# NNUE-style forward pass: the kernel's end without flag or branch on SyncE and VectorE, the general path moved to ScalarE and GpSimd

## Chip, core, metric

One core of a Trainium2 chip. The metric is the device time of one execution in microseconds, the median over runs. Engines: PE is TensorE, DVE VectorE, ACT ScalarE, POOL GpSimd, SP SyncE.

## What is computed

For 1024 rows, two sparse 0/1 feature matrices of 1024 x 5128 are multiplied by one weight table, mixed by side, clipped and passed through three small layers:

```python
w = w_in @ W_ft + b_ft                      # 1024 x 5128 by 5128 x 128
b = b_in @ W_ft + b_ft
l0 = us * concatenate([w, b]) + them * concatenate([b, w])
l0 = clip(l0, 0, 1)
l1 = clip(l0 @ W1 + b1, 0, 1)               # 256 -> 32
l2 = clip(l1 @ W2 + b2, 0, 1)               # 32 -> 32
return l2 @ Wo + bo                         # 32 -> 1
```

## The kernel before

The 1024 rows are four groups of 256. The features are 40 tiles of 128, plus 8 left over that come in once with the bias. SP loads x for each group into `x_ring` (lines 192 to 206), in parts; the last group comes in 16 pieces. VectorE converts two tiles at a time to fp32r into `x_unit` (`convert`, line 387), and TensorE multiplies them by a high and a low part of the weights (`multiply`, lines 284 and 285) into the PSUM tile `ft`, one bank per group. The products are exact only where x needs no more bits than the converted form keeps. So ScalarE reads the lower 16 bits of every value of x beside this and sums them into `low_sums` (`sum_low`, line 259; the last pieces by the loop of lines 272 to 276).

While a later group is multiplied, the one before it is mixed by side (`mix`, lines 389 to 418), and its head runs in turns between TensorE (`layer`, lines 305, 309, 312) and VectorE (`clip_l1`, `clip_l2`, `copy_y`, lines 422, 426, 430). For the last group this stands at the end. Between its steps VectorE takes the maximum of `low_sums` (line 480), TensorE adds it up over partitions (line 345), and VectorE turns it into the integer flag `redo` (line 483, semaphore `redo_known`): 1 if any value of x has low bits set, else 0.

When `y_ready` has counted four groups, SP stores `y_sb` to `out` (line 209, semaphore `out_stored`, 16 when it is done). Then comes the **general path**. Three engines each wait for `redo_known`, load the flag into a register and branch:

- TensorE (lines 349 and 350): with the flag set, it multiplies all groups again in full fp32 and runs the head again.
- VectorE (lines 487 to 497): with the flag set, it waits for the first store and mixes and clips again.
- SP (lines 210 to 232): it loads the flag, waits for the store, and, with the flag set, loads all of x again (`again_landed`, `again_used`) and stores a second time.

ScalarE ends after its last sum and GpSimd after spreading `us` and `them` over the partitions (`partition_broadcast`, line 247). Behind the last statement of each engine stands the end of the block that was opened in the function's body; the profile books its instructions under line 103: each engine's DRAIN with a count, GpSimd's wait for the four others, and the release.

Of the kernel before, what the change touches and what calls it, by code (L numbers as in the profile page):

```python
# [19 lines left out]
ALU = mybir.AluOpType  # L20
ACT = mybir.ActivationFunctionType
AX_X = mybir.AxisListType.X

P = 128
# [3 lines left out]
GR = 256  # L28
GC = 2 * GR
GROUPS = ROWS // GR  # L30
FULL = GROUPS - 1
HR = GR // 2
HC = GC // 2
TILES = FEATS // P
REM = FEATS - TILES * P
T = 8
SLOTS = TILES // T
# [8 lines left out]
MIXES = FULL + 2  # L46
# [27 lines left out]
Q = P // L2  # L74
# [27 lines left out]
def build(nc, x_main, x_last, x_rem, w_main, small, row, out):  # L102
    with ExitStack() as ctx:
        def sb(name, shape, dt=F32):
            return ctx.enter_context(nc.sbuf_tensor(name, shape, dt))

        def sem(name):
            return ctx.enter_context(nc.semaphore(name))
# [16 lines left out]
        redo = sb("redo", [1, 1], I32)  # L125
# [5 lines left out]
        l0 = sb("l0", [P, 2, GR])  # L131
        l1 = sb("l1", [P, GR // Q])
        l2 = sb("l2", [P, GR // Q])
        y_sb = sb("y_sb", [Q, ROWS // Q])

        ft = ctx.enter_context(nc.psum_tensor("ft", [P, MIXES, GC], F32))
# [6 lines left out]
        def head_sums(i):  # L143
            return bc[0:(P, P, Q)[i], i, 0:GR // Q]
# [29 lines left out]
        low_maxed = sem("low_maxed")  # L174
        low_totalled = sem("low_totalled")
        redo_known = sem("redo_known")
        again_landed = [sem(f"again_landed{c}") for c in range(SLOTS)]
        again_used = [sem(f"again_used{c}") for c in range(SLOTS)]

# [2 lines left out]
        @block.sync  # L182
        def _(sp):
            def tiles_free(r, end):

                sp.wait_ge(converted, UNITS * (r - 1) + -(-end // UT))
                if r == 1:
                    sp.wait_ge(checked, sum(a < end for a, _ in FIRST))
                else:
                    sp.wait_ge(checked, len(FIRST) + len(PARTS) * (r - 2) + sum(a < end for a, _ in PARTS))  # L190

            for k, (a, b) in enumerate(FIRST):
                if k < len(W_FIRST):
                    c, d = W_FIRST[k]
                    sp.dma_start(w_sb[:, c:d], w_main[:, c:d]).then_inc(w_landed[k], 16)  # L195
                sp.dma_start(x_ring[:, GC * a:GC * b],  # L196
                             x_main[0, :, a:b].rearrange("p t n -> p (t n)")).then_inc(first_landed[k], 16)
            for r in range(1, FULL):
                for c, (a, b) in enumerate(PARTS if r == FULL - 1 else WHOLE_PARTS):
                    tiles_free(r, b)  # L200
                    sp.dma_start(x_ring[:, GC * a:GC * b],
                                 x_main[r, :, a:b].rearrange("p t n -> p (t n)")).then_inc(x_landed[c], 16)
            for k, (a, b) in enumerate(PIECES):
                tiles_free(FULL, -(-b // 2))
                sp.dma_start(x_ring[:, HC * a:HC * b],
                             x_last[:, HC * a:HC * b]).then_inc(piece_landed[k], 16)

            sp.wait_ge(y_ready, GROUPS)
            sp.dma_start(out, y_sb[:, :]).then_inc(out_stored, 16)
            sp.wait_ge(redo_known, 1)  # L210
            general = sp.value_load(redo[:, :], min_val=0, max_val=1)
            sp.wait_ge(out_stored, 16)
            with sp.If(general != 0):
                halves = x_last.rearrange("p (h t n) -> p h t n", h=2, n=HC)
                for c in range(SLOTS):
                    for a in (0, T // 2):
                        sp.dma_start(x_full[:, c, a:a + T // 2],
                                     x_main[0, :, T * c + a:T * c + a + T // 2]).then_inc(again_landed[c], 16)
                with sp.Fori(1, FULL) as g:
                    for c in range(SLOTS):  # L220
                        sp.wait_ge(again_used[c], g)
                        for a in (0, T // 2):
                            sp.dma_start(x_full[:, c, a:a + T // 2],
                                         x_main[g, :, T * c + a:T * c + a + T // 2]).then_inc(again_landed[c], 16)
                for c in range(SLOTS):
                    sp.wait_ge(again_used[c], FULL)
                    for h in range(2):
                        sp.dma_start(x_full[:, c, :, HC * h:HC * h + HC],
                                     halves[:, h, T * c:T * c + T]).then_inc(again_landed[c], 16)
                sp.wait_ge(y_ready, 2 * GROUPS)  # L230
                sp.dma_start(out, y_sb[:, :]).then_inc(out_stored, 16)
                sp.wait_ge(out_stored, 32)

        @block.gpsimd
        def _(pool):
            nc.gpsimd.memset(w2_sb[:, :], 0.0).then_inc(blocks_cleared, 1)
            nc.gpsimd.memset(wo_sb[:, :], 0.0).then_inc(blocks_cleared, 1)
            pool.wait_ge(blocks_cleared, 2)
            pool.wait_ge(small_landed, 16)
            for q in range(Q):  # L240
                rows = slice(L2 * q, L2 * q + L2)
                nc.gpsimd.tensor_copy(w2_sb[rows, L3 * q:L3 * q + L3],
                                      small_sb[rows, W2_AT:W2_AT + L3]).then_inc(blocks_set, 1)
                nc.gpsimd.tensor_copy(wo_sb[rows, q:q + 1], small_sb[rows, WO_AT:WO_AT + 1]).then_inc(blocks_set, 1)
            pool.wait_ge(blocks_set, 2 * Q)
            pool.wait_ge(row_landed, 16)
            nc.gpsimd.partition_broadcast(ut[:, :, :].rearrange("p k n -> p (k n)"), row_sb[:, 0:2 * ROWS]).then_inc(ut_spread, 1)  # L247

        @block.scalar
        def _(act):  # L250
            act.dma_start(small_sb[:, :], small).then_inc(small_landed, 16)
            act.wait_ge(ones_set, 1)
            act.dma_start(xr_sb[0:P:APART, :], x_rem).then_inc(rem_landed, 16)
            act.dma_start(row_sb[:, :].rearrange("o (k n) -> o k n", k=SPREAD), row[:, :, 0:ROW]).then_inc(row_landed, 16)

            def sum_low(buf, a, b, place):

                low = x_ring[:, a:b].bitcast(U16)[:, 0::2]
                nc.scalar.activation(low_copy[:, buf, 0:b - a], low, ACT.Copy, accum_out=place).then_inc(checked, 1)  # L259

            for k, (a, b) in enumerate(FIRST):
                act.wait_ge(first_landed[k], 16)
                if k >= 2:
                    act.wait_ge(checked, k - 1)
                sum_low(k % 2, GC * a, GC * b, low_sums[:, k:k + 1])
            with act.Fori(1, FULL) as r:
                for c, (a, b) in enumerate(PARTS):
                    i = len(PARTS) * (r - 1) + len(FIRST) + c
                    act.wait_ge(x_landed[c], 16 * r)
                    act.wait_ge(checked, i - 1)  # L270
                    sum_low(c % 2, GC * a, GC * b, low_sums[:, bass.ds(i, 1)])
            for k, (a, b) in enumerate(PIECES):
                i = CHECKS - len(PIECES) + k
                act.wait_ge(piece_landed[k], 16)
                act.wait_ge(checked, i - 1)
                sum_low(k % 2, HC * a, HC * b, low_sums[:, i:i + 1])

        @block.tensor
        def _(pe):
# [85 lines left out]
        def _(dve):  # L365
# [54 lines left out]
            def clip_l1(s):  # L420
                dve.wait_ge(h1_done, s + 1)
                nc.vector.tensor_scalar(l1[:, :], head_sums(0), 0.0, 1.0, ALU.max, ALU.min).then_inc(l1_ready, 1)  # L422

            def clip_l2(s):
                dve.wait_ge(h2_done, s + 1)
                nc.vector.tensor_scalar(l2[:, :], head_sums(1), 0.0, 1.0, ALU.max, ALU.min).then_inc(l2_ready, 1)  # L426

            def copy_y(s, g):
                dve.wait_ge(hy_done, s + 1)
                nc.vector.tensor_copy(y_sb[:, bass.ds(g * (GR // Q), GR // Q)], head_sums(2)).then_inc(y_ready, 1)  # L430
# [53 lines left out]
            clip_l2(FULL)  # L484
            copy_y(FULL, FULL)

            dve.wait_ge(redo_known, 1)
            general = dve.value_load(redo[:, :], min_val=0, max_val=1)
            with dve.If(general != 0):
                dve.wait_ge(out_stored, 16)  # L490
                with dve.Fori(0, GROUPS) as g:
                    dve.wait_ge(again_used[SLOTS - 1], g + 1)
                    for i in range(4):
                        mix(i, g + MIXES, ft[:, g], g * GR, GR)
                    clip_l1(g + GROUPS)
                    clip_l2(g + GROUPS)
                    copy_y(g + GROUPS, g)


# [42 lines left out]
```

## Time and profile before

| | |
|---|---|
| median of 3 runs | 119.09 us (118.78 to 119.18) |
| profiled execution | 118.52 us |
| its span, first to last instruction | 116.7 us |
| granted TensorE clock, mean | 0.943 of full |
| busy: PE / DVE / ACT / POOL | 94.3 / 79.2 / 78.4 / 4.9 us |
| read from HBM | 44.75 MB, 384 GB/s over the span |

The busy times are of compute instructions. Loads of registers, branches, waits and DRAINs belong to an engine's sequencer and are not in them; the view by source line shows them, with the letter q behind the engine's name (PEldq is TensorE's). Its start times are rounded to 0.1 us; where a finer start is wanted, the view is asked for a stretch of 0.02 us, and it shows only what stands in it.

### The profile page before, as it was taken

The numbers are of one execution on the slowest core, as the hardware profiler recorded it, in microseconds if no ns is written. First come the engines' busy times: TensorE is split into PE (matmuls) and PEld (weight loads), VectorE is DVE, ScalarE is ACT, GpSimd is POOL, SyncE is SP. The second block draws the span as 40 slices with busy tenths as digits, with TensorE's granted clock in tenths as the row PEclk, the third lists the DMA queues.
The fourth block names the chain that finished last, engine by engine and source line by source line (L and its number), as shares of the span: only waits on it lengthen the run. The fifth ranks groups of instructions, "written<-read, shape, count | busy, mean of one in ns | idle before, by whom it ended". The sixth has DMA issues, their size and how long they took to land.

```text
span 116.7 us, 1573 instructions
## 1 busy us (share of the span) xinstructions
PE 94.3 (81%) x516; PEld 72.1 (62%) x516; DVE 79.2 (68%) x151; ACT 78.4 (67%) x69; POOL 4.9 (4%) x15
## 2 busy tenths in 40 slices
PE   0049257899888895999989698999999999999951
PEld 0045044676555583767568465676689889899930
DVE  1449282999999997472744797456658955796561
ACT  0333061958759594875959669596998887799900
POOL 1266000000000000000000000000000000000000
PEclk9999955579999999999999999999999999999995
DMA  3999999999999999999999999999999999999100
GB/s 73 430 455 399 444 427 438 432 421 416 438 449 416 421 427 424 427 421 433 433 427 421 427 438 427 427 410 416 424 424 421 413 421 421 414 403 366 41 0 10
DMA packets 5279, 44.85 MB, mean 384 GB/s; under 512 B 612, under 2 KB 1144, under 8 KB 2072
## 3 DMA queue, kind: packets, MB, share of 16 engines
q1 hardware_dynamic: 5048, 44.57, 91.4%
q10 hardware_dynamic: 224, 0.19, 0.5%
q8 instruction: 4, 0.07, 0.2%
q14 instruction: 3, 0.02, 0.1%
HBM read 44.75 MB, written 0.00 MB: 384 GB/s over the span
## 4 chain that ended last, share of the span: by engine, by line
DMA 50%; PE 28%; DVE 13%; issue 5%; SPq 2%; ACT 0%; DVEq 0%; ACTq 0%
DMA x_ring<-x_main 50%; PE ft L284 13%; PE ft L285 12%; DVE x_unit L387 7%; DVE w_low L381 2%; PE bc L295 1%; SPq L196 1%; DVE mixed L413 1%; PE bc L305 1%; DVE w_high L380 1%; SPq L195 1%; PE bc L309 1%; PE bc L312 1%; DVE by_side L406 1%; DVE by_side L377 1%
## 5 line engine op out<-in xcount | busy, mean ns | idle before, releaser
L259 ACT ACTIVATE low_copy<-x_ring 128x2048 uint8<-128x2048 uint16 (+6 forms) x34 | 75.0, 2208 | 29.9 <-DMA x_ring<-x_main 27.0
L284 PE MATMUL ft<-x_unit,w_high 128*128 128x512 f32 (+1 forms) x200 | 71.8, 375 | 11.2 <-DVE x_unit L387 10.9
L285 PE MATMUL ft<-x_unit,w_low 128*128 128x512 f32 (+1 forms) x200 | 68.6, 359 | 0.0
L387 DVE CAST x_unit<-x_ring 128x1024 fp32r<-128x1024 f32 (+3 forms) x85 | 53.9, 681 | 21.1 <-DMA x_ring<-x_main 15.3
L284 PEld LDWEIGHTS ft<-x_unit,w_high 128*128 128x128 f32 x200 | 39.2, 196 | 24.5 <-issue 8.6
L285 PEld LDWEIGHTS ft<-x_unit,w_low 128*128 128x128 f32 x200 | 39.4, 197 | 4.5
L292 PE MATMUL ft<-xr_sb,small_sb 32*128 32x512 f32 (+1 forms) x10 | 2.1, 945 | 7.3 <-DMA xr_sb<-x_rem 7.3
L381 DVE TENSOR_TENSOR w_low<-w_sb,by_side 128x512 fp32r<-128x512 f32 x10 | 6.8, 684 | 0.0
L259 ACT ACTIVATION_READ_ACCUMULATOR low_copy<-x_ring 128x1 f32 (+1 forms) x34 | 6.4, 187 | 0.0
L377 DVE TENSOR_SCALAR by_side<-w_sb 128x512 uint32<-128x512 uint32 x10 | 4.2, 418 | 3.2 <-DMA w_sb<-w_main 3.2
L292 PEld LDWEIGHTS ft<-xr_sb,small_sb 32*128 32x128 f32 x10 | 1.2, 312 | 7.5 <-issue 7.3
L380 DVE CAST w_high<-by_side 128x512 fp32r<-128x512 f32 x10 | 4.3, 427 | 0.3
L295 PEld LDWEIGHTS bc<-ones_row,row_sb 1*128 1x128 f32 (+1 forms) x24 | 2.6, 148 | 2.7 <-issue 2.1
L295 PE MATMUL bc<-ones_row,row_sb 1*128 1x64 f32 (+1 forms) x24 | 4.2, 265 | 0.0
L259 ACT ACT_TABLE_LOAD x1 | 1.3, 1283 | 2.7 <-issue 2.7
L413 DVE TENSOR_TENSOR mixed<-by_side 128x512 f32<-128x512 f32 (+1 forms) x5 | 2.9, 580 | 0.1
L422 DVE TENSOR_SCALAR l<-bc 128x64 f32<-128x64 f32 x4 | 0.9, 222 | 2.9 <-PE bc L305 2.9
L426 DVE TENSOR_SCALAR l<-bc 128x64 f32<-128x64 f32 x4 | 0.9, 224 | 2.7 <-PE bc L309 2.7
L247 POOL PARTITION_BROADCAST ut<-row_sb x1 | 2.5, 2512 | 1.0 <-DMA row_sb<-row 1.0
L305 PE MATMUL bc<-l,small_sb 128*32 128x64 f32 x64 | 1.8, 225 | 0.9 <-DVE l L417 0.9
L430 DVE COPY y_sb<-bc 4x64 f32 (+1 forms) x4 | 0.8, 210 | 2.3 <-PE bc L312 2.3
L406 DVE TENSOR_TENSOR by_side<-ft,ut 128x512 f32<-128x512 f32 x2 | 1.4, 692 | 1.4 <-PE ft L285 1.4
(24 smaller groups left out, 15.9 us busy)
## 6 DMA issues: line engine op xcount, KB each, us to landing
x_ring<-x_main SPq DMA_DIRECT2D x13, 2048.0 KB, 21.1
x_ring<-x_last SPq DMA_DIRECT2D x7, 1024.0 KB, 18.5
x_ring<-x_main SPq DMA_DIRECT2D x4, 1024.0 KB, 16.4
w_sb<-w_main SPq DMA_DIRECT2D x1, 2048.0 KB, 11.0
x_ring<-x_last SPq DMA_DIRECT2D x1, 768.0 KB, 19.9
x_ring<-x_last SPq DMA_DIRECT2D x2, 384.0 KB, 20.4
x_ring<-x_last SPq DMA_DIRECT2D x1, 640.0 KB, 20.1
w_sb<-w_main SPq DMA_DIRECT2D x1, 512.0 KB, 3.9
```

The lines of the kernel that those rows point to most:

```text
L259: nc.scalar.activation(low_copy[:, buf, 0:b - a], low, ACT.Copy, accum_out=place).then_inc(checked, 1)
L284: nc.tensor.matmul(bank, w_high[:, w0 + t], x[:, t], start=False, stop=False)
L285: mm = nc.tensor.matmul(bank, w_low[:, w0 + t], x[:, t], start=False, stop=stop and t == tiles - 1)
L292: nc.tensor.matmul(bank, small_sb[rows, WR_AT:WR_AT + L1], xr_sb[rows, a:b], start=True, stop=False)
L295: nc.tensor.matmul(head_sums(i), head_bias[i], ones_row[:, :], start=True, stop=False)
L305: mm = nc.tensor.matmul(sums[L2 * q:L2 * q + L2], w1[side], x, start=False, stop=side == 1)
L377: nc.vector.tensor_scalar(w_cut[:, i % 2].bitcast(U32), w.bitcast(U32), HIGH_BITS, None, ALU.bitwise_and).then_inc(w_masked, 1)
L380: nc.vector.tensor_copy(high, w_cut[:, i % 2]).then_inc(w_split, 1)
L381: nc.vector.tensor_tensor(low, w, w_cut[:, i % 2], ALU.subtract).then_inc(w_split, 1)
L387: nc.vector.tensor_copy(x_unit[:, buf, 0:b - a], x_ring[:, a:b]).then_inc(converted, 1)
L406: nc.vector.tensor_tensor(by, sums, of, ALU.mult).then_inc(mix_step, 2)
L413: nc.vector.tensor_tensor(rows(mixed[:, 0:2 * n]), us, them[:, :, ::-1], ALU.add).then_inc(mix_step, 1)
```

## The change

SP and VectorE end with a plain wait for the store; both no longer read the flag. ScalarE reads the flag after its sums and holds what SP did with the flag set (loads of x, second store), together with moving the sums of PSUM to SBUF, since GpSimd does its mixing and clipping from SBUF tiles (`again_sb`, `again_head`). GpSimd reads the flag after its broadcast and holds what VectorE did with the flag set. TensorE is as before. Two SBUF tiles and four semaphores are added.

```diff
+        again_sb = sb("again_sb", [P, GC])
+        again_head = sb("again_head", [P, 2, GR // Q])
...
+        again_copied = sem("again_copied")
+        again_mixed = sem("again_mixed")
+        again_clipped = sem("again_clipped")
+        again_layer = sem("again_layer")
...
             sp.wait_ge(y_ready, GROUPS)
             sp.dma_start(out, y_sb[:, :]).then_inc(out_stored, 16)
-            sp.wait_ge(redo_known, 1)
-            general = sp.value_load(redo[:, :], min_val=0, max_val=1)
             sp.wait_ge(out_stored, 16)
-            with sp.If(general != 0):
-                halves = x_last.rearrange("p (h t n) -> p h t n", h=2, n=HC)
-                for c in range(SLOTS):
-                    for a in (0, T // 2):
-                        sp.dma_start(x_full[:, c, a:a + T // 2],
-                                     x_main[0, :, T * c + a:T * c + a + T // 2]).then_inc(again_landed[c], 16)
...
-                sp.wait_ge(y_ready, 2 * GROUPS)
-                sp.dma_start(out, y_sb[:, :]).then_inc(out_stored, 16)
-                sp.wait_ge(out_stored, 32)
...
             nc.gpsimd.partition_broadcast(ut[:, :, :].rearrange("p k n -> p (k n)"), row_sb[:, 0:2 * ROWS]).then_inc(ut_spread, 1)
+
+            pool.wait_ge(redo_known, 1)
+            with pool.If(pool.value_load(redo[:, :], min_val=0, max_val=1) != 0):
+                for g in range(GROUPS):
+                    pool.wait_ge(again_copied, g + 1)
+                    for h in range(2):
+                        row = GR * g + HR * h
+                        for s in range(2):
+                            nc.gpsimd.tensor_tensor(us[:, h, s], raw[:, h, s], ut[:, 0, row:row + HR],
+                                                    ALU.mult).then_inc(again_mixed, 1)
+                            nc.gpsimd.tensor_tensor(them[:, h, s], raw[:, h, s], ut[:, 1, row:row + HR],
+                                                    ALU.mult).then_inc(again_mixed, 1)
...
+                    for i, (to, ready) in enumerate(((l1, l1_ready), (l2, l2_ready))):
+                        pool.wait_ge(again_layer, 2 * g + i + 1)
+                        nc.gpsimd.tensor_scalar(to[:, :], again_head[:, i], 0.0, 1.0, ALU.max, ALU.min).then_inc(ready, 1)
...
                 sum_low(k % 2, HC * a, HC * b, low_sums[:, i:i + 1])
+
+            act.wait_ge(redo_known, 1)
+            with act.If(act.value_load(redo[:, :], min_val=0, max_val=1) != 0):
+                def copy_out(g):
+                    act.wait_ge(again_used[SLOTS - 1], g + 1)
+                    nc.scalar.activation(again_sb[:, :], ft[:, g], ACT.Copy).then_inc(again_copied, 1)
...
+                act.wait_ge(out_stored, 16)
+                for g in range(GROUPS):
+                    for c in range(SLOTS):
+                        if g > 0:
+                            act.wait_ge(again_used[c], g)
+                        for i in range(2):
+                            if g < FULL:
+                                a = T * c + T // 2 * i
+                                act.dma_start(x_full[:, c, T // 2 * i:T // 2 * (i + 1)],
+                                              x_main[g, :, a:a + T // 2]).then_inc(again_landed[c], 16)
...
+                    if g > 0:
+                        copy_out(g - 1)
+                copy_out(FULL)
+                act.wait_ge(y_ready, 2 * GROUPS)
+                act.dma_start(out, y_sb[:, :]).then_inc(out_stored, 16)
+                act.wait_ge(out_stored, 32)
...
             copy_y(FULL, FULL)
 
-            dve.wait_ge(redo_known, 1)
-            general = dve.value_load(redo[:, :], min_val=0, max_val=1)
-            with dve.If(general != 0):
-                dve.wait_ge(out_stored, 16)
-                with dve.Fori(0, GROUPS) as g:
-                    dve.wait_ge(again_used[SLOTS - 1], g + 1)
-                    for i in range(4):
-                        mix(i, g + MIXES, ft[:, g], g * GR, GR)
-                    clip_l1(g + GROUPS)
-                    clip_l2(g + GROUPS)
-                    copy_y(g + GROUPS, g)
+            dve.wait_ge(out_stored, 16)
```

## Rows read from the trace of the kernel before

**Rows 1.** The page: span, and the chain that ended last by engine.
```profile
span 116.7 us, 1573 instructions
...
DMA 50%; PE 28%; DVE 13%; issue 5%; SPq 2%; ACT 0%; DVEq 0%; ACTq 0%
```
**Rows 2.** The chain in order of time, its end: start us, us, what.
```profile
113.99 0.39 PE bc L312 x2
114.38 0.02 issue
114.41 0.21 DVE y_sb L430
```
**Rows 3.** The timeline from 113 us: start us, us, engine, line, operation.
```profile
113.10 0.14 DVE L483 TENSOR_SCALAR redo<-ft 1x1 int32<-1x1 f32 x1
...
114.65 0.34 SPq L209 DMA_DIRECT2D out<-y_sb  x1
```
**Rows 4.** Line 211, SP reads the flag: ns min/median/max, first and last start.
```profile
L211 SPq TENSOR_LOAD <-redo x1: 552/552/552, 115.0 to 115.0; - x1
L211 SPq FUSED_REGOPS  x1: 181/181/181, 115.6 to 115.6; - x1
L211 SPq SEQ_ASSERT  x1: 24/24/24, 115.9 to 115.9; - x1
```
**Rows 5.** Line 213, asked from 115.92 to 115.94 (nothing from 115.90 to 115.92).
```profile
L213 SPq COMPARE_BRANCH  x1: 45/45/45, 115.9 to 115.9; - x1
```
**Rows 6.** Line 103, asked from 116.42 to 116.44 (nothing from 116.40 to 116.42).
```profile
L103 SPq DRAIN  x1: 48/48/48, 116.4 to 116.4; - x1
```
**Rows 7.** Line 103, the block's end on the other engines, whole run.
```profile
L103 POOLq EVENT_SEMAPHORE  x2: 17/17/17, 116.5 to 116.6; - x2
L103 POOLq DRAIN  x1: 2622/2622/2622, 8.0 to 8.0; - x1
L103 ACTq DRAIN  x1: 692/692/692, 110.3 to 110.3; - x1
L103 PEldq DRAIN  x1: 72/72/72, 115.3 to 115.3; - x1
L103 DVEq DRAIN  x1: 76/76/76, 115.9 to 115.9; - x1
```
**Rows 8.** By stretch: us, busy of PE, PEld, DVE, ACT, POOL, PEclk, DMA share, GB/s.
```profile
115.40:115.60 0.20, 0.00 (x0) 0.00 (x0) 0.00 (x0) 0.00 (x0) 0.00 (x0) 0.50 0.07 21
115.60:115.88 0.28, 0.00 (x0) 0.00 (x0) 0.00 (x0) 0.00 (x0) 0.00 (x0) 0.50 0.00 0
115.88:115.90 0.02, 0.00 (x0) 0.00 (x0) 0.00 (x0) 0.00 (x0) 0.00 (x0) 0.50 3.32 819
...
116.48:116.51 0.03, 0.00 (x0) 0.00 (x0) 0.00 (x0) 0.00 (x0) 0.00 (x0) 0.50 0.87 273
```
**Rows 9.** Lines 488 and 489, VectorE reads the flag and branches.
```profile
L488 DVEq TENSOR_LOAD <-redo x1: 557/557/557, 114.4 to 114.4; - x1
...
L489 DVEq COMPARE_BRANCH  x1: 67/67/67, 115.3 to 115.3; - x1
```
**Rows 10.** The chain in order of time around VectorE's wait of line 476.
```profile
110.78 0.03 issue
110.81 0.02 DVEq L476
110.83 0.04 issue
110.88 0.70 DVE by_side L406
```
**Rows 11.** Line 350, TensorE reads the flag and branches.
```profile
L350 PEldq TENSOR_LOAD <-redo x1: 484/484/484, 114.0 to 114.0; - x1
...
L350 PEldq COMPARE_BRANCH  x1: 363/363/363, 114.9 to 114.9; - x1
```
**Rows 12.** The timeline: the last work of ScalarE and of GpSimd.
```profile
110.33 0.19 ACT L259 ACTIVATION_READ_ACCUMULATOR low_copy<-x_ring 128x1 f32 x1
110.42 0.40 ACT L259 ACTIVATE low_copy<-x_ring 128x256 uint8<-128x256 uint16 x1
...
110.73 0.19 ACT L259 ACTIVATION_READ_ACCUMULATOR low_copy<-x_ring 128x1 f32 x1
...
8.09 2.51 POOL L247 PARTITION_BROADCAST ut<-row_sb  x1 [1.00 <-DMA row_sb<-row]
```
**Rows 13.** The page's table of DMA queues: packets, MB, share of 16 engines.
```profile
q8 instruction: 4, 0.07, 0.2%
q14 instruction: 3, 0.02, 0.1%
```

More of the change, by code:

```diff
@@ L209, in _ @@
             sp.dma_start(out, y_sb[:, :]).then_inc(out_stored, 16)
-            sp.wait_ge(redo_known, 1)
-            general = sp.value_load(redo[:, :], min_val=0, max_val=1)
             sp.wait_ge(out_stored, 16)
-            with sp.If(general != 0):
-                halves = x_last.rearrange("p (h t n) -> p h t n", h=2, n=HC)
-                for c in range(SLOTS):
-                    for a in (0, T // 2):
-                        sp.dma_start(x_full[:, c, a:a + T // 2],
-                                     x_main[0, :, T * c + a:T * c + a + T // 2]).then_inc(again_landed[c], 16)
[L219 to L229, printed above, removed]
-                sp.wait_ge(y_ready, 2 * GROUPS)
-                sp.dma_start(out, y_sb[:, :]).then_inc(out_stored, 16)
-                sp.wait_ge(out_stored, 32)
         @block.gpsimd
@@ L247, in _ @@
             nc.gpsimd.partition_broadcast(ut[:, :, :].rearrange("p k n -> p (k n)"), row_sb[:, 0:2 * ROWS]).then_inc(ut_spread, 1)
+            pool.wait_ge(redo_known, 1)
+            with pool.If(pool.value_load(redo[:, :], min_val=0, max_val=1) != 0):
+                raw = again_sb[:, :].rearrange("p (h s r) -> p h s r", h=2, s=2)
+                us, them = (by_side[:, k].rearrange("p (h s r) -> p h s r", h=2, s=2) for k in range(2))
+                both = mixed[:, :].rearrange("p (h s r) -> p h s r", h=2, s=2)
+                for g in range(GROUPS):
[7 more added lines that the diff above has]
+                                                    ALU.mult).then_inc(again_mixed, 1)
+                    pool.wait_ge(again_mixed, 12 * g + 8)
+                    for h in range(2):
+                        for s in range(2):
+                            nc.gpsimd.tensor_tensor(both[:, h, s], us[:, h, s], them[:, h, 1 - s],
+                                                    ALU.add).then_inc(again_mixed, 1)
+                    pool.wait_ge(again_mixed, 12 * g + 12)
+                    for h in range(2):
+                        for s in range(2):
+                            clipped = nc.gpsimd.tensor_scalar(l0[:, s, HR * h:HR * h + HR], both[:, h, s], 0.0, 1.0,
+                                                              ALU.max, ALU.min)
+                            if h == 1 and s == 1:
+                                clipped.then_inc(l0_ready, 1)
+                            else:
+                                clipped.then_inc(again_clipped, 1)
+                    pool.wait_ge(again_clipped, 3 * (g + 1))
+                    for i, (to, ready) in enumerate(((l1, l1_ready), (l2, l2_ready))):
+                        pool.wait_ge(again_layer, 2 * g + i + 1)
+                        nc.gpsimd.tensor_scalar(to[:, :], again_head[:, i], 0.0, 1.0, ALU.max, ALU.min).then_inc(ready, 1)
         @block.scalar
@@ L276, in _ @@
                 sum_low(k % 2, HC * a, HC * b, low_sums[:, i:i + 1])
+            act.wait_ge(redo_known, 1)
[3 more added lines that the diff above has]
+                    nc.scalar.activation(again_sb[:, :], ft[:, g], ACT.Copy).then_inc(again_copied, 1)
+                    act.wait_ge(h1_done, GROUPS + g + 1)
+                    nc.scalar.activation(again_head[:, 0], head_sums(0), ACT.Copy).then_inc(again_layer, 1)
+                    act.wait_ge(h2_done, GROUPS + g + 1)
+                    nc.scalar.activation(again_head[:, 1], head_sums(1), ACT.Copy).then_inc(again_layer, 1)
+                    act.wait_ge(hy_done, GROUPS + g + 1)
+                    nc.scalar.activation(y_sb[:, GR // Q * g:GR // Q * (g + 1)], head_sums(2), ACT.Copy).then_inc(y_ready, 1)
+                halves = x_last.rearrange("p (h t n) -> p h t n", h=2, n=HC)
+                act.wait_ge(out_stored, 16)
[8 more added lines that the diff above has]
+                                              x_main[g, :, a:a + T // 2]).then_inc(again_landed[c], 16)
+                            else:
+                                act.dma_start(x_full[:, c, :, HC * i:HC * i + HC],
+                                              halves[:, i, T * c:T * c + T]).then_inc(again_landed[c], 16)
+                    if g > 0:
[4 more added lines that the diff above has]
+                act.wait_ge(out_stored, 32)
         @block.tensor
```

## The prediction

> **What bounds the kernel now.** The change touches only the last microseconds, so I read from the end back. First the span and the chain that ended last [rows 1]: 116.7 us, half of it loads of x and most of the rest TensorE and VectorE work on x. None of that is edited. The chain in order of time [rows 2] shows how the arithmetic ends: TensorE's third head layer, then VectorE's copy of y at 114.41 us for 0.21 us. The timeline of the end [rows 3] adds the flag (VectorE line 483, over at 113.24) and the store, issued by SP at 114.65 for 0.34 us. Nothing is counted as busy after that, but the span runs on for 1.7 us, and this stretch is the whole subject. It has to be read instruction by instruction, by source line.
>
> SP goes from the store straight into reading the flag: a load of 552 ns, register work of 181, an assertion of 24 [rows 4]. Then comes its branch, 45 ns, which starts between 115.92 and 115.94 and carries the wait for the store [rows 5]. The next thing on SP is the DRAIN of the closing barrier, which starts between 116.42 and 116.44 [rows 6]. So 0.50 us pass from the start of a taken branch to the next instruction, with only 45 ns of it busy. The barrier is in one view [rows 7]: TensorE has arrived by 115.4, VectorE by 116.0 (115.9 plus 76 ns), ScalarE by 111.0, and SP last, at 116.47. GpSimd collects at 116.5 and lets all go at 116.6; the span ends 0.2 us after SP arrived. So **SP's taken branch sets the end**, and before it the store.
>
> When did the store land? The table by stretch [rows 8] has 21 GB/s from 115.40 to 115.60, which is 4.2 KB, the store's 4 KB; then no traffic till 115.88. So the data are on their way until 115.6 and the completion is between 115.6 and 115.93, where the branch that waits for it starts. SP's assertion ended at about 115.9 as well, so the branch alone does not say which of the two released it. I take 115.91, the late end, because a last packet is not yet a confirmed one, and because it is the careful end; the early end goes into the range.
>
> **The change part by part.** The flag is 0 in this run: no row of the general path (lines 351 to 362) is in the trace. So neither the 40 loads and the second store that move to ScalarE's queue, nor GpSimd's arithmetic, nor the wait for the store inside the branch is executed; SP's and POOL's queues see no transfer more or less. What is executed:
>
> 1. SP loses the load, the register work, the assertion and the branch. Load to assertion is 552 + 181 + 24 ns plus gaps, from 115.0 to 115.9, and lay beside the store's flight, so it is worth nothing as long as the store lands at 115.91. The branch lay behind the landing: its 0.50 us are on the path. In its place stands a plain wait, then the DRAIN.
>
> 2. VectorE loses the same sequence [rows 9] and gets the wait for the store. It arrived at 116.0, so its load and branch were hidden by SP by 0.5 us. Now it too cannot arrive before the store. Nothing is queued behind this wait but its DRAIN, and only GpSimd's collecting waits for that. Price of a wait: the chain [rows 10] shows VectorE's wait of line 476 starting 0.03 after what released it, and the next instruction 0.07 after that start. So landing 115.91, wait 115.94, DRAIN 116.01, arrived 116.01 + 0.076 = 116.08. SP's DRAIN is shorter (48 ns against 76), so VectorE comes last by a hair.
>
> 3. Sum: the last arrival moves from 116.43 + 0.048 = 116.48 to 116.08, **0.40 us earlier**. The rest of the barrier is unchanged.
>
> 4. ScalarE and GpSimd gain a wait for the flag, a load of it, register work, an assertion and a taken branch. Neither has that in this trace, so the price is taken from the nearest rows: VectorE from 114.4 to its DRAIN at 115.9 [rows 7, 9], 1.5 us; SP 1.4 us from 115.04 [rows 4, 6]; TensorE 1.3 us, where the branch itself shows 363 ns but the DRAIN follows at once [rows 11]. Upper end 1.5, lower end 1.3; I take 1.5. ScalarE's last check is over at 110.9 [rows 12] and it sits idle; GpSimd has nothing after its broadcast at 8.1 to 10.6 [rows 12]. Both start at the flag, 113.24 + 0.03, and arrive at 114.8 to 114.9. The cover is the store's landing and the 116.08 of step 2, 1.2 us of it. If that cover were gone, each would be worth its full 1.5 us.
>
> 5. Longer streams for ScalarE and GpSimd, two more tiles, four more semaphores: no instruction of the first 110 us changes. I cost this at nothing, with a scatter of 0.15 us either way for a new build.
>
> The profiled execution took 118.52 us, 1.8 more than its span; with 0.40 off it would be 118.12. It lies 0.57 below the median of the runs, 119.09, so the forecast for the median is 119.09 - 0.40 = **118.69 us**.
>
> At step 1 a rule can be weighed against the row. The row gives 0.50 us from the branch to the DRAIN on SP, and about 0.5 on VectorE (branch at 115.3, DRAIN at 115.9) [rows 7, 9]. The Trainium skill, Advanced Engine Details and Errata, section Control Flow Timing, gives about 108 ns for a compare-and-branch. By that figure SP's DRAIN would follow its branch by 0.1 us, the branch would be worth no more than the new wait that takes its place, and the sum would be zero; that outcome is rival E. The trace does not agree with it for this branch, and the measured row decides.
>
> **The rivals.**
>
> *A. The gain stays inside the span and is swallowed behind it.* 1.8 us of the time lie outside the span, and I cannot see them. At 115.88 to 115.90 a 16 KB packet starts (819 GB/s in 0.02 us; 3.32 of 16 engines in 0.02 us is 1.06 us of one engine), so it runs to 116.95, past the end of the span [rows 8]. It starts 0.6 us after TensorE's DRAIN, and the page lists such packets as instruction queues [rows 13]. TensorE is not edited. If what follows the barrier on TensorE needs those instructions, it can't start before 116.95 whatever SP does, and the 0.40 is lost: 119.0 to 119.1. For it: the packet's end is 0.3 us after the barrier. Against it: TensorE's DRAIN ran 0.6 us before the fetch began, so the code it stood in was there, and the fetch looks like one ahead of need.
>
> *B. One fetch on ScalarE or GpSimd behind the new branch.* The skipped body is about a hundred instructions on each. A fetch starts 0.6 us after the landing and lasts 0.42 us (small: 0.87 of 16 engines in 0.03 us) or 1.06 (large) [rows 8]. Large, if needed before the next instruction: 114.8 + 0.6 + 1.06 = 116.5, 0.4 past VectorE's 116.08, which eats the gain: 119.1. Small: 115.8, hidden. Against it: TensorE skips a body of about the same length (lines 351 to 362) and its DRAIN follows 0.06 us behind the branch.
>
> *C. Slower: two fetches in a row,* first the body's code that follows the branch, then the target's. With the small size 114.8 + 2 x (0.6 + 0.42) = 116.85, 0.37 later than SP arrives today: 119.09 + 0.37 = 119.5; with the large one 114.8 + 2 x 1.66 = 118.1 and 120.7. It decides as soon as the pair costs over 1.7 us. None of the three taken branches here shows more than 0.56 us. The Trainium skill, Runtime: NRT & Kernel Launch, section Instruction fetch mechanics, says that a taken branch whose target is outside the current two pages of code stalls until that page has been fetched; that would be B or C here. The three branches of this trace don't show such a stall.
>
> *D. The store lands earlier than I take it.* At 115.6 the last arrival would be 115.6 + 0.10 + 0.076 = 115.78, a gain of 0.70 and 118.4. SP's assertion ending at the same moment as the branch starts leaves it possible. Likewise if SP, no longer having branched, has less to do in the 1.8 us behind the span.
>
> *E. The half microsecond is not the branch's, and the change doesn't do what it says:* if the 0.45 us between branch and DRAIN belonged to the end of the program's block, they would stand behind the new wait too: 119.1. Against it: ScalarE and GpSimd end without a branch, and their DRAINs start at 110.3 and 8.0 [rows 7], while their last work (110.33 to 110.92, 8.09 to 10.6 [rows 12]) is still ahead or under way; no gap of half a microsecond stands in front of them.
>
> **How the numbers follow.** What a measurement of this kernel can tell from no change is about 0.3%, 0.36 us, and my forecast of 0.40 is just above it. Forecast 0.60; D 0.13; A 0.12; B 0.05; C 0.06; E 0.03; the last 0.01 is unassigned. With a scatter of 0.15 around 0.40, nearly four tenths of the forecast's own share (0.23) fall within 0.3% and 0.37 are faster. So faster 0.37 + 0.13 = 0.50; within 0.3% 0.23 + 0.12 + 0.05 + 0.03 = 0.43, of which I give 0.02 to slower, since A, B and E sit near no gain at all and scatter too; slower 0.06 + 0.02 and the last 0.01, 0.09. The range goes from D's 118.4 less a little scatter, 118.3, to A's and B's 119.1 plus scatter, 119.25; outside it are C and the extremes.
>
> **What would show it.** In the profile after: SP's closing DRAIN within 0.1 us of the store's landing, with no line-211-like load on SP or VectorE; VectorE's DRAIN last or level with it, 1.36 us after the issue starts (114.65 to 116.01); a flag load of about 0.55 us on ScalarE and GpSimd from about 113.27, their DRAINs by 114.9; span 116.3. A DRAIN of ScalarE or GpSimd after VectorE's would prove step 4 wrong; a span shorter by 0.4 with an unchanged time would show rival A.

## The result, and the profile after

The changed kernel is **slower**: 119.50 us (119.46 to 119.73, 8 runs) against 118.75 us for the kernel before in the same comparison (118.59 to 119.18, 8 runs). The ratio is 1.0059, 95% interval 1.0042 to 1.0076, so some 0.7 us lost where 0.4 was to be won. The profiled execution took 119.46 us with a span of 117.2, against 118.52 and 116.7. So the span grew by 0.5 us, and what lies outside it grew from 1.8 to 2.2 us: there are two losses, and one of them can't be seen in the span.

The rows of GpSimd's flag (now at line 234), then the block's end in the kernel after, by source line (durations in ns min/median/max, first and last start in us):

```profile
L234 POOLq TENSOR_LOAD <-redo x1: 498/498/498, 113.5 to 113.5; - x1
L234 POOLq FUSED_REGOPS  x1: 170/170/170, 114.0 to 114.0; - x1
L234 POOLq SEQ_ASSERT  x1: 24/24/24, 114.2 to 114.2; - x1
L234 POOLq COMPARE_BRANCH  x1: 45/45/45, 114.2 to 114.2; - x1
```

```profile
L103 POOLq EVENT_SEMAPHORE  x2: 17/17/17, 117.0 to 117.1; - x2
L103 ACTq DRAIN  x1: 8/8/8, 114.4 to 114.4; - x1
L103 POOLq DRAIN  x1: 111/111/111, 114.7 to 114.7; - x1
L103 PEldq DRAIN  x1: 8/8/8, 115.5 to 115.5; - x1
L103 SPq COMPARE_BRANCH  x1: 33/33/33, 116.8 to 116.8; - x1
L103 DVEq COMPARE_BRANCH  x1: 51/51/51, 116.8 to 116.8; - x1
L103 SPq DRAIN  x1: 7/7/7, 116.9 to 116.9; - x1
L103 DVEq DRAIN  x1: 17/17/17, 117.0 to 117.0; - x1
```

Much of this is as forecast. ScalarE and GpSimd read the flag from 113.5 and reach their DRAINs at 114.4 and 114.7, two microseconds ahead of need. SP's DRAIN follows its wait by 0.15 us, not by 0.50 [rows 5, 6]. (The plain wait is carried by a branch to the block's end, which each engine has there.) But SP and VectorE are both released only at 116.8, and the two have nothing in common there but the store. In stretches of 0.02 us, SP's release is at 116.76 to 116.78. The store was issued as before, 0.07 later, by the timeline:

```profile
114.48 0.21 DVE L482 COPY y_sb<-bc 4x64 f32<-4x64 f32 x1 [0.37 <-PE bc L364]
114.72 0.35 SPq L215 DMA_DIRECT2D out<-y_sb  x1
```

So from issue to release it now takes 2.04 us, where the kernel before took 1.28 (114.65 to 115.93 [rows 3, 5]). The table by stretch of the kernel after (us; busy of PE, PEld, DVE, ACT, POOL; granted clock; DMA share of 16 engines; GB/s) shows what is in the store's way:

```profile
115.48:115.57 0.09, 0.00 (x0) 0.00 (x0) 0.00 (x0) 0.00 (x0) 0.00 (x0) 0.50 0.07 23
115.57:115.59 0.02, 0.00 (x0) 0.00 (x0) 0.00 (x0) 0.00 (x0) 0.00 (x0) 0.50 1.04 410
115.59:115.88 0.29, 0.00 (x0) 0.00 (x0) 0.00 (x0) 0.00 (x0) 0.00 (x0) 0.50 0.01 4
115.88:115.96 0.08, 0.00 (x0) 0.00 (x0) 0.00 (x0) 0.00 (x0) 0.00 (x0) 0.50 0.04 13
115.96:116.58 0.62, 0.00 (x0) 0.00 (x0) 0.00 (x0) 0.00 (x0) 0.00 (x0) 0.50 0.00 0
```

A packet is booked with its bytes and time where it starts. In the second row 410 GB/s for 0.02 us are 8.2 KB, and a share of 1.04 of 16 engines is 0.33 us of one engine: one 8 KB packet, running until about 115.9. The store is four packets of 1 KB. In the kernel before all four start between 115.40 and 115.60 [rows 8]; here the first row holds two (2.1 KB), the third one (1.2 KB), and **the last starts at 115.88 to 115.96, as the 8 KB packet ends**. SP is released at 116.76, 0.86 us after that packet's start; in the kernel before it was 0.40.

### The profile page after: what moved, and what is told of

Read it like the earlier page. It is cut to its first block, busy times and chain, and to the rows that moved or that the text cites. A ratio compares the mean times of both kernels' runs of the same rounds, so it can differ in the third digit from the quotient of the medians.

```text
span 117.2 us, 1573 instructions
## 1 busy us (share of the span) xinstructions
PE 93.4 (80%) x516; PEld 70.9 (60%) x516; DVE 79.3 (68%) x151; ACT 78.4 (67%) x69; POOL 4.8 (4%) x15
## 4 chain that ended last, share of the span: by engine, by line
DMA 50%; PE 25%; DVE 15%; issue 5%; SPq 2%; ACT 0%; DVEq 0%; ACTq 0%
DMA x_ring<-x_main 50%; PE ft L336 12%; PE ft L337 10%; DVE x_unit L439 8%; DVE w_low L433 3%; DVE w_high L432 1%; SPq L202 1%; PE bc L347 1%; DVE mixed L465 1%; DVE by_side L429 1%; PE bc L357 1%; SPq L201 1%; PE bc L361 1%; DVE by_side L458 1%; PE bc L364 1%
## 5 line engine op out<-in xcount | busy, mean ns | idle before, releaser
L336 PEld LDWEIGHTS ft<-x_unit,w_high 128*128 128x128 f32 x200 | 38.6, 193 | 26.1 <-issue 7.5
L337 PEld LDWEIGHTS ft<-x_unit,w_low 128*128 128x128 f32 x200 | 38.8, 194 | 4.3
L460 DVE TENSOR_TENSOR by_side<-ft,ut 128x512 f32 (+1 forms) x3 | 2.1, 687 | 0.3 <-PE ft L337 0.3
```

The lines of the kernel that those rows point to most:

```text
L336: nc.tensor.matmul(bank, w_high[:, w0 + t], x[:, t], start=False, stop=False)
L337: mm = nc.tensor.matmul(bank, w_low[:, w0 + t], x[:, t], start=False, stop=stop and t == tiles - 1)
```

## The experiments

Each kernel was compared with the kernel before on one chip, but not all rows on the same chip, so rows are compared by their ratios. Times are medians. "Issue to release" goes from the start of the store's issue to the start of the instruction of SP that carries the wait for it; "outside" is the profiled time less its span.

| kernel | ratio to before (95%) | median, before's | issue to release | release to end of span | outside |
|---|---|---|---|---|---|
| before | | | 1.28 | 0.75 | 1.84 |
| after | 1.0059 (1.0042-1.0076) | 119.50, 118.75 | 2.04 | 0.46 | 2.24 |
| e1 both read late | 1.0016 (1.0005-1.0027) | 118.67, 118.57 | 1.29 | 0.46 | 2.30 |
| e2 ScalarE late | 1.0064 (1.0050-1.0078) | 119.28, 118.57 | 1.81 | 0.46 | 2.23 |
| e3 GpSimd late | 1.0014 (1.0001-1.0026) | 118.71, 118.57 | 1.28 | 0.46 | 2.24 |
| e4 no branch on either | 1.0014 (1.0003-1.0024) | 118.77, 118.57 | 1.28 | 0.45 | 2.33 |
| e5 SP's half alone | 0.9983 (0.9967-0.9999) | 118.65, 118.74 | 1.28 | 0.37 | 1.86 |
| e6 VectorE's half alone | 1.0045 (1.0028-1.0063) | 119.29, 118.74 | 1.28 | 0.76 | 2.21 |
| e7 SP reads first | 0.9960 (0.9945-0.9975) | 118.34, 118.74 | 1.28 | 0.38 | 1.89 |
| e8 GpSimd late, VectorE padded | 0.9983 (0.9973-0.9994) | 118.51, 118.74 | 1.30 | 0.46 | 1.91 |
| e9 GpSimd's body short | 1.0005 (0.9993-1.0017) | 118.62, 118.52 | 1.28 | 0.46 | 2.33 |
| e10 VectorE padded only | 1.0032 (1.0021-1.0044) | 118.93, 118.52 | 1.77 | 0.46 | 1.82 |
| e11 before, GpSimd jumps | 1.0050 (1.0033-1.0067) | 119.15, 118.52 | 2.10 | 0.76 | 1.88 |

The columns are to be read apart from each other: the first of the last three takes only two kinds of value (1.3, or 1.8 to 2.1), and so does the last (1.8 to 1.9, or 2.2 to 2.3). Each asks for a cause of its own. The last column is of the profiled executions; taken over all runs the two kinds stay apart, 1.73 to 1.95 us in one and 2.14 to 2.36 in the other.

### What delays the store

My theory F was that a code fetch that follows one of the two early branches sits in the store's way. The rival, theory L, was that the store is slow by the layout: other places of tiles, other semaphores, the plain wait.

**e1, e2, e3:** both engines, or one of them, wait for the fourth y before they read the flag, so that they branch after the store was issued.

```diff
+            pool.wait_ge(y_ready, GROUPS)        # e1, e3
             pool.wait_ge(redo_known, 1)
             with pool.If(pool.value_load(redo[:, :], min_val=0, max_val=1) != 0):
...
+            act.wait_ge(y_ready, GROUPS)         # e1, e2
             act.wait_ge(redo_known, 1)
             with act.If(act.value_load(redo[:, :], min_val=0, max_val=1) != 0):
```

> ScalarE and GpSimd wait for the fourth y (y_ready) before they read the flag, so their branches come some 1.2 us later, after the store has been issued; nothing else differs from the changed kernel. Theory F (the code fetches that follow the two early branches sit on the DMA engines when the store's four packets come, and its completion is 0.8 us late): the branches now come at about 115.6, their fetches at 116.6 or later, the store lands 1.25 us after its issue starts as in the kernel before, and the time is 0.3 us below the kernel before, about 118.4 to 118.5. Theory L (the store is slow through the layout: another place of y_sb, other semaphores, a plain wait in place of the branch): the store stays 2.0 us from issue to landing, and with the later arrivals the time is 119.5 or more.

> Only ScalarE waits for the fourth y before it reads the flag; GpSimd branches at 114.24 as in the changed kernel. Theory F with ScalarE's fetch as the one in the way: store lands 1.25 us after its issue, time 118.5. Theory F with GpSimd's fetch as the one in the way: unchanged at 119.5. Theory L: 119.5.

> Only GpSimd waits for the fourth y before it reads the flag; ScalarE branches early. Theory F with GpSimd's fetch in the way: 118.5. With ScalarE's: 119.5. If each of the two delays the store, both single kernels stay near 119.5 and only the one with both late is fast. Theory L: 119.5.

With GpSimd late the store takes 1.28 us again; with only ScalarE late it stays at 1.81. So it is **GpSimd's branch, and that it comes early**: theory L is out, and ScalarE's branch at the same moment does no harm. In e2 the 8 KB packet starts 0.4 us earlier than in the kernel after, and the store's last packet again starts where it ends (0.38 us from 115.18 to 115.20 on, so 115.57). By stretch:

```profile
115.18:115.20 0.02, 0.00 (x0) 0.00 (x0) 0.00 (x0) 0.00 (x0) 0.00 (x0) 1.00 1.19 410
115.20:115.34 0.14, 0.00 (x0) 0.00 (x0) 0.00 (x0) 0.00 (x0) 0.00 (x0) 1.00 0.00 0
115.34:115.52 0.18, 0.00 (x0) 0.00 (x0) 0.00 (x0) 0.00 (x0) 0.00 (x0) 0.75 0.06 17
115.52:115.56 0.04, 0.00 (x0) 0.00 (x0) 0.00 (x0) 0.00 (x0) 0.00 (x0) 0.50 0.00 0
115.56:115.64 0.08, 0.00 (x0) 0.00 (x0) 0.00 (x0) 0.00 (x0) 0.00 (x0) 0.50 0.04 13
```

In e3 the store's 4 KB go out in one piece, with nothing beside them (by stretch; the 16 KB packet at the end is of the kind of [rows 8]):

```profile
115.40:115.58 0.18, 0.00 (x0) 0.00 (x0) 0.00 (x0) 0.00 (x0) 0.00 (x0) 1.00 0.08 23
115.58:115.99 0.41, 0.00 (x0) 0.00 (x0) 0.00 (x0) 0.00 (x0) 0.00 (x0) 0.89 0.00 0
115.99:116.01 0.02, 0.00 (x0) 0.00 (x0) 0.00 (x0) 0.00 (x0) 0.00 (x0) 0.50 3.64 819
```

But the time did not come down to 118.4, as F had it: it is 118.7, no better than the kernel before. The span is 116.4, shorter by 0.3, and the gain is lost outside it.

**e4** leaves the flag, the branch and the general path out on ScalarE and GpSimd (not executed with these inputs).

```diff
-            pool.wait_ge(redo_known, 1)
-            with pool.If(pool.value_load(redo[:, :], min_val=0, max_val=1) != 0):
...
-            act.wait_ge(redo_known, 1)
-            with act.If(act.value_load(redo[:, :], min_val=0, max_val=1) != 0):
...
```

> ScalarE and GpSimd have no flag and no branch at all: the general path's part on these two engines is left out (it isn't executed with these inputs). SP and VectorE end with the plain wait as in the changed kernel, the tiles and semaphores are kept. Theory F: no early fetch, store lands 1.25 us after its issue, 118.4. Theory L: the layout is the same as in the changed kernel, so 119.5. If the time were like the kernel before, 118.75, the plain wait would be worth nothing.

The store is as fast as before, which again speaks for F, but at 118.77 F's number was wrong too. Even with no branch at all on the two engines the plain ends gain nothing: 2.33 us lie outside the span.

**e9** asks what about GpSimd's branch it is, the jump or its length. It leaves out three of the four groups of GpSimd's general path, which isn't executed here.

```diff
-                for g in range(GROUPS):
+                for g in range(1):
                     pool.wait_ge(again_copied, g + 1)
```

> The changed kernel with GpSimd's body behind the flag cut from four groups to one (three groups of the general path's mixing and clipping are left out), so GpSimd still reads the flag and jumps at 114.24, but over a quarter of the code. Theory F in the form that the jump has to reach into another block of code: no stall of 0.4 us between GpSimd's branch and its DRAIN (0.1 instead), no 8 KB fetch at 115.2 to 115.6, store lands 1.26 us after its issue, span 116.4, time 118.7 (VectorE's 0.4 behind the span stays). If the early jump or GpSimd's load of the flag itself delays the store: still 1.8 to 2.0 from issue to landing, 119.1 to 119.5.

GpSimd's branch and DRAIN in e9, from the views of lines 234 and 103:

```profile
L234 POOLq COMPARE_BRANCH  x1: 45/45/45, 114.0 to 114.0; - x1
...
L103 POOLq DRAIN  x1: 41/41/41, 114.2 to 114.2; - x1
```

Over a quarter of the code, GpSimd's DRAIN comes 0.16 us after the start of its branch, where it took 0.46 in the kernel after (branch from 114.24, DRAIN at 114.70). No 8 KB packet comes ahead of the store or beside it, and the store takes 1.28 us. By stretch:

```profile
114.80:115.30 0.50, 0.00 (x0) 0.00 (x0) 0.00 (x0) 0.00 (x0) 0.00 (x0) 1.00 0.00 0
115.30:115.48 0.18, 0.00 (x0) 0.00 (x0) 0.00 (x0) 0.00 (x0) 0.00 (x0) 1.00 0.08 23
115.48:115.86 0.38, 0.00 (x0) 0.00 (x0) 0.00 (x0) 0.00 (x0) 0.00 (x0) 1.00 0.00 0
```

Reading the flag and jumping early are harmless; **GpSimd's jump over its whole body costs a stall of 0.3 us more and has a fetch behind it**, and the store pays for it. Whether the length of the jump decides or the place in the code where it ends, e9 doesn't separate. ScalarE speaks for the place: in the kernel after it jumps over a body of about the same length, its DRAIN comes 0.18 us after the start of its branch (114.24 to 114.42), and no packet follows that can be laid to it (in e3 it still jumps early, and the 8 KB packet is gone).

The Trainium skill, Runtime: NRT & Kernel Launch, section Instruction fetch mechanics, says that a taken branch whose target is outside the current two pages of code must wait until the target has been fetched. The trace agrees only in that such a jump costs more, 0.46 us against 0.16. It doesn't show a fetch that the engine waited for: between GpSimd's branch and its DRAIN the DMA engines start nothing (kernel after, by stretch), and the 8 KB packet starts 0.88 us behind the DRAIN.

```profile
114.24:114.70 0.46, 0.21 (x2) 0.02 (x2) 0.21 (x1) 0.00 (x0) 0.00 (x0) 1.00 0.00 0
```

**e11** adds GpSimd's jump to the kernel before, and a one-column tile for the body to name.

```diff
...
+            pool.wait_ge(redo_known, 1)
+            with pool.If(pool.value_load(redo[:, :], min_val=0, max_val=1) != 0):
+                for k in range(110):
+                    nc.gpsimd.memset(spare[:, 0:1], 0.0)
```

> The kernel before plus one thing: GpSimd waits for the flag, loads it and jumps over 110 one-column memsets of a spare tile; SP, ScalarE and VectorE as before. Theory F: GpSimd's fetch meets the store's packets here too, the store lands 0.5 to 0.8 us later than in the kernel before, span 117.2 to 117.4, time 119.1 to 119.5. If the delay needs SP's plain end or ScalarE's branch: as before, 118.6 to 118.7.

This alone makes the kernel slower by 0.6 us: 1.0050, 2.10 from issue to release. The 8 KB packet starts in the second stretch and takes 0.3 us; the store's last packet starts in the fourth:

```profile
115.35:115.46 0.11, 0.00 (x0) 0.00 (x0) 0.00 (x0) 0.00 (x0) 0.00 (x0) 1.00 0.06 19
115.46:115.50 0.04, 0.00 (x0) 0.00 (x0) 0.00 (x0) 0.00 (x0) 0.00 (x0) 1.00 0.55 230
115.50:115.76 0.26, 0.00 (x0) 0.00 (x0) 0.00 (x0) 0.00 (x0) 0.00 (x0) 1.00 0.00 0
115.76:115.84 0.08, 0.00 (x0) 0.00 (x0) 0.00 (x0) 0.00 (x0) 0.00 (x0) 1.00 0.04 13
```

### What lies outside the span

**e5, e6:** the two halves of the change apart. Theory V lays the time outside the span to VectorE's end without a jump, theory S to SP's. In e5 ScalarE has only SP's loads and second store, and GpSimd has nothing; in e6 SP is as before and GpSimd reads late.

```diff
# e5: SP plain, VectorE as before
             sp.dma_start(out, y_sb[:, :]).then_inc(out_stored, 16)
             sp.wait_ge(out_stored, 16)
...
             dve.wait_ge(redo_known, 1)
             general = dve.value_load(redo[:, :], min_val=0, max_val=1)
             with dve.If(general != 0):
...
# e6: VectorE plain, SP as before
             sp.dma_start(out, y_sb[:, :]).then_inc(out_stored, 16)
             sp.wait_ge(redo_known, 1)
             general = sp.value_load(redo[:, :], min_val=0, max_val=1)
...
             dve.wait_ge(out_stored, 16)
```

> SP's half of the change alone: SP ends with the plain wait, ScalarE reads the flag and holds the loads and the second store; VectorE keeps its flag, branch and mixing as in the kernel before, GpSimd has nothing. Theory V (what the plain ends win in the span is given back in the closing code behind it, and by VectorE, which no longer jumps and meets its next block of code there): VectorE jumps as before, so the stretch behind the span stays 1.85 us, the span is 0.35 shorter, 118.2 to 118.3. Theory S (it is SP that meets the new block in the closing): 2.25 behind the span, 118.6 to 118.7.

> VectorE's half alone: VectorE ends with the plain wait, ScalarE copies and GpSimd mixes with the flag set (GpSimd reads the flag late, after the fourth y, so that its fetch is out of the store's way); SP keeps the flag, the branch and the loads as in the kernel before. Theory V: no gain in the span (SP's branch still sets it, span as before) and 0.4 more behind it, 118.9 to 119.0. Theory S: like the kernel before, 118.6.

It is **VectorE's plain end** that costs outside the span: 2.21 with it, 1.86 without. e6 came out slower than V said (119.29 for 119.0), and e5's gain is smaller than said: 0.2% where V had 0.4. In both profiles the last copy of y starts later than in the kernel before (114.59 and 114.95 against 114.41), for reasons that lie before the end and that I did not pursue; the last three columns of the table are free of that.

**e8** is e3 (GpSimd late) with VectorE's end moved in its code and nothing changed at the end itself; **e10** is the same with GpSimd's early branch.

```diff
             nc.vector.memset(mixed[:, 0:1], 0.0).then_inc(x_landed[len(PARTS) - 1], 16)
+            for k in range(30):
+                nc.vector.memset(y_sb[:, k:k + 1], 0.0)
```

> The changed kernel with GpSimd's late read of the flag, and 30 one-column memsets of y_sb more on VectorE at its start, where it waits for the first weights; its later code is pushed back by 30 instructions and nothing else changes. If the 0.4 us behind the span hang on where VectorE's end lies in its blocks of code, they go away (118.25), as VectorE crosses into the next block before its end; the fetch of it is then in the trace ahead of the end. If they hang on the missing jump itself, they stay (118.7).

> The changed kernel with the 30 memsets on VectorE at its start and GpSimd's flag read early, as changed. Two separate causes: the store's delay stays (1.8 to 2.0 us from issue to landing, span 117.0 to 117.2), the stretch behind the span is 1.9, time 119.0 to 119.1, half-way between the changed kernel and the one with both mended. One common cause: 118.5.

Thirty more instructions on VectorE make the kernel **faster**: outside the span 1.91 in place of 2.24 (e3), and a ratio of 0.9983 in place of 1.0014. The time is 118.51, not the 118.25 that was expected; what lies outside the span came out as said, but the copy of y starts at 114.53, where e3's starts at 114.39. The page's table of DMA queues shows where the fetch went. It reads, for e3 first and then for e8 (packets, MB, share of 16 engines):

```profile
q14 instruction: 2, 0.02, 0.0%
```

```profile
q14 instruction: 3, 0.02, 0.1%
```

One more 8 KB packet lies inside the span; in the trace it starts at 107.97 us, beside VectorE's conversions. In its place e3 has an 8 KB packet behind the end of its span of 116.4 us, and e8 has nothing there. By stretch, e3 first and then e8:

```profile
118.08:118.10 0.02, 0.00 (x0) 0.00 (x0) 0.00 (x0) 0.00 (x0) 0.00 (x0) 0.50 1.60 410
```

```profile
116.66:120.00 3.34, 0.00 (x0) 0.00 (x0) 0.00 (x0) 0.00 (x0) 0.00 (x0) 0.70 0.00 0
```

Only VectorE's code differs between the two. So with the padding VectorE's code crosses into its next block 8 us before the end, and without it the crossing falls into the closing behind the span. All thirteen traces agree: the seven kernels with 2.2 to 2.3 us outside have an 8 KB packet that starts 1.7 to 2.0 us behind their span, and the other six have none later than 0.5 us behind it. In the kernel before, VectorE's own branch at 115.3 did the crossing. Its fetch is the packet at 116.48 of [rows 8], 1.2 us behind the branch: in e5, where no engine but TensorE and VectorE makes such a jump, an 8 KB packet starts at 117.04, again 1.2 us behind VectorE's branch. How the late fetch comes to cost 0.3 to 0.4 us of time can't be read, since no instruction behind the span is in the trace. e10 comes out between the kernel after and e8, at 118.93 (119.0 was expected), with a span of 117.0 and 1.82 outside: two causes that add.

### A version that beats both

**e7** leaves all work where it was. SP reads the flag ahead of the store and branches right behind the store's issue; its wait for the store comes last.

```diff
+            sp.wait_ge(redo_known, 1)
+            general = sp.value_load(redo[:, :], min_val=0, max_val=1)
             sp.wait_ge(y_ready, GROUPS)
             sp.dma_start(out, y_sb[:, :]).then_inc(out_stored, 16)
-            sp.wait_ge(redo_known, 1)
-            general = sp.value_load(redo[:, :], min_val=0, max_val=1)
-            sp.wait_ge(out_stored, 16)
             with sp.If(general != 0):
+                sp.wait_ge(out_stored, 16)
...
                 sp.wait_ge(out_stored, 32)
+            sp.wait_ge(out_stored, 16)
```

> The kernel before with one thing moved: SP loads the flag while it waits for y, branches right behind the issue of the store and waits for the store last, in front of the block's end (inside the branch there is a wait of its own). All engines keep their part of the general path. SP's 0.5 us of branch then lie beside the store's flight. If the branch's price is a stall that the flight can cover: span 0.4 shorter, behind the span 1.85 as before, time 118.2. If SP's wait at the end brings the stall back behind the span: 118.6. If SP's own fetch, 0.6 us behind its branch, met the store's packets: above 119.

118.34 us, ratio 0.9960 (0.9945 to 0.9975), so 0.4 us under the kernel before and a little over the 118.2 expected. Its block's end, from the view of line 103:

```profile
L103 DVEq DRAIN  x1: 75/75/75, 116.5 to 116.5; - x1
L103 SPq COMPARE_BRANCH  x1: 38/38/38, 116.5 to 116.5; - x1
L103 SPq DRAIN  x1: 7/7/7, 116.7 to 116.7; - x1
```

The flag is read while SP waits for y, SP branches at 115.7 while the store flies, and when it lands (116.5) there is only the wait. From release to the end of the span 0.38 us are left of 0.75, and 1.89 outside is as before. The profiled execution was the slowest of its runs (118.79 of 118.05 to 118.79) and its copy of y started at 115.0, so its span of 116.9 says nothing by itself.

## Why the prediction was wrong, point by point

**What ends last** was read rightly: SP's branch, 0.50 us. Taking it away gains 0.29 us in the span (release to end 0.75 to 0.46, and 0.45 to 0.46 in all eight kernels with both plain ends), not 0.40. The mis-sized term is step 2's price of a wait: I took the 0.07 us from a wait's start to VectorE's next instruction and 76 ns of DRAIN; VectorE's closing branch and DRAIN took from 116.77 to 116.99, 0.22 us in place of 0.15.

**The landing at 115.91** was read rightly for the kernel before, and its rival D was wrong: where nothing is in the way, every kernel has 1.28 to 1.30 us from issue to release, with SP reading the flag meanwhile or not.

**Step 4 is the step that failed.** The two new branches were priced as time on their own engines (1.5 us, measured 1.0 and 1.2) and their cover was found ample, which it was. I counted the transfers in the general path and not the one that the jump itself sets off, though [rows 8] show such packets after the old jumps and rivals B and C are made of them. I let them cost only the engine that jumped. Rival B even had this fetch, over at 115.8 and "hidden": it was over at 115.9, and it was hidden from GpSimd's arrival and not from the store. The real cost was to the store. It is 0.76 us in the kernel after; e1 and e3 take it away, e9 shows that the flag and an early jump by themselves don't cause it, and e11 adds it to the kernel before. The branches of the kernel before did no such harm since they came later: its fetches start at 115.88 and later, when the store's packets were out. The earliest jump of the kernel before is TensorE's at 114.9; the change has one at 114.2, and a fetch 1.1 to 1.4 us behind it (after, e2, e10, e11) comes just where the store goes out.

**Rivals C and E.** C named 119.5 for two small fetches in a row, and 119.50 was measured. That is luck: C had GpSimd arrive at 116.85, and its DRAIN started at 114.70. E, the half microsecond as a part of the block's end, was wrong: behind the plain wait SP's DRAIN follows after 0.15 us. But the half microsecond is not the price of every taken branch either, and the sentence that the three branches of the kernel before show no stall was a misreading: from the start of the branch to the next instruction they took 0.42 to 0.56 us, where e9's short jump took 0.16.

**Step 2 failed in a second way:** VectorE's branch was "hidden by SP", so removing it would cost nothing. It carried VectorE into its next block of code ahead of the closing, and without it 0.40 us came back outside the span (1.84 to 2.24), shown by e5, e6 and e8. Rival A had the place, behind the span, but the wrong engine: it blamed TensorE's 16 KB fetch, which is there in e5, e7 and e8 too, where nothing is lost (in e5 it starts at 116.54 and takes 1.25 us, so it ends almost 1 us behind the span, and 1.86 us lie outside).

**The sum** of the profiled executions: the store is issued 0.07 later, 0.76 more to its release, 0.29 less after it, 0.40 more outside make 0.94, and 119.46 - 118.52 is 0.94.

Left open: the store's last packet starts only 0.1 to 0.3 us late, but SP's release is late by 0.5 to 0.8 us. In e2 the packet starts 0.99 us behind the issue, where it is 0.88 in the kernel before, and the release is 0.53 late. So the packet that waits behind the fetch is the smaller part of the loss; the jump causes all of it (e3, e9, e11), but by what way the rest arises was not found. Nor was it tried which DMA engine the fetches use, or whether ScalarE's jump, free of stall and fetch in this layout, would stay so in another.

## What to carry to other kernels

A branch can cost more than its engine's time: a jump into code further off, as GpSimd's here, had a code fetch 1.1 to 1.4 us behind it, and where that met a small transfer on the path that sets the end, the transfer paid. So put the flag and the jump where nothing small is about to fly: behind the store's issue, as in e7, not just ahead of it. And measure the whole time beside the span: what an edit takes away at the end of a program can come back in the closing, and there even thirty useless instructions can help by moving a crossing to a place where it is covered.

## What the runs showed of the hardware

- Where an 8 KB packet for instructions ran beside the store (kernel after, e2, e10, e11), the last of the store's 1 KB packets started within 0.01 us of that packet's end, 0.1 to 0.3 us later than otherwise, and SP was released 0.5 to 0.8 us later.
- A taken branch was followed by the next instruction 0.16 us after its start when it passed over a quarter of GpSimd's body, and 0.46 us when it passed over all of it; 0.18 us when ScalarE's passed over a body of about the length of the latter.
- In the eight kernels with both plain ends, 0.45 to 0.46 us pass from the store's release to the end of the span; with SP's alone, 0.37.
- Whether VectorE's fetch of its next block of code started at 107.97 us or 1.7 us behind the span was worth 0.3 us of the time outside the span (e8 against e3).
